# A phasor recurrence with a gated ternary FFN on eight cores: even and odd times apart, scans at even times only

## The chip, the cores and the metric

One Trainium2 chip, eight cores, one program on all. Each core computes one sequence of the batch (512 times of 128 channels) with the same weights; nothing is exchanged. The time is the device time of the slowest core, in microseconds.

## The reference

For each of the 8 sequences x (512 x 128):

```python
xn = layernorm(x)                                  # over the 128 channels, eps 1e-5
k_real = xn @ Wk; v = xn @ Wv                      # 512 x 1024 (16 heads of 64)
k = exp(1j * 10 * k_real)
rotors = exp(1j * t * freqs)                       # t = 0..511, one frequency per channel
out_pos   = real(cumsum(v * rotors) * conj(rotors)) / sqrt(t + 1)
out_assoc = real(cumsum(v * conj(k shifted one time on, 0 at t = 0)) * k) / sqrt(t + 1)
s = (out_pos * gate_pos + out_assoc * gate_assoc) @ Wo        # 1024 -> 128, gates per head
tern(u, w) = (u / (rms(u) + 1e-8)) @ (sign(w) * (abs(w) > 0.5 * mean(abs(w)))).T
g = silu(tern(gelu(tern(xn, w_up)), w_down))                  # 128 -> 512 -> 128
out = x + s * g
```

All in float32.

## The kernel before

**Layout.** Channels lie on the 128 partitions, times along the rows. The 1024 channels are 8 blocks c = 0..7 (`CB`). For a block, the cosine and the sine part (j = 0, 1) of each quantity are 512 long. xn is transposed by TensorE to xnT. keys(c) and values(c) are three products each, in the fp32r type, of a high and a low part (`split_product`, L701 to 708), into two alternating PSUM banks `ps_k` and `ps_v`.

**Keys.** ScalarE's `whole` (L559) rounds the key's turns to whole ones by adding 1.5 * 2^23, VectorE's `fraction` (L309) leaves the rest, and ScalarE's `key_trig` (L565) takes Abs and two Sines: `trig`. The rotors come likewise: `rotor_x` (GpSimd, L221), `rotor_m` (ScalarE, L534), `rotor_r` (VectorE, L316), `rotor_trig` (ScalarE, L540), in five groups of blocks, for 257 times only: the second half of the sequence uses the rotors of the first, in a frame turned by those of time 256.

**Position part.** `copy_v` (ScalarE, L589) copies v times the gate to SBUF; `bind` (GpSimd, L233) or, in blocks 0, 5 and 7 in whole or half, `bind_pos` (VectorE, L321) multiplies it with the rotors. `scan_pos` (VectorE, L341) sums each half of 256 times with TENSOR_TENSOR_SCAN (operand times a row of ones in PSUM, plus the element), for both j: four scans. Between the halves the state is turned by `turn_state` and `carry_state`, on ScalarE in blocks 1 to 6 (L575) and on VectorE in 0 and 7 (L359, L366). `probe_pos` (GpSimd, L250) multiplies the sums with the rotors.

**Associative part.** `bind_assoc` (VectorE, L375) multiplies v, the gate and the trig of the time before; `scan_assoc` (L384) sums 512 times for each j; `probe_assoc` (GpSimd, L260) multiplies with trig. TensorE's `project` (L718) adds both parts, times Wo, to one bank `ps_proj`, still transposed.

**FFN.** `magnitudes` (ScalarE, L606) sums |w|; `thresholds` and `ternary` (VectorE, L395 and L401) make the ternary weights from `is_lt` and `is_gt`. The four `up` products (L739) and `hidden` (Gelu, ScalarE, L598) alternate between two banks, `h_back` and `copy_h` transpose h, `squares` takes its sum of squares, `down` (L753) gives y transposed, which is copied and turned back. `silu` (L624) makes the gate gt.

**Order.** Each engine has its own list of instructions, written out by hand, with semaphores between them. VectorE's (L443 to 530) for block c: first scans of position, bind_assoc(c), fraction(c+2), second scans of block c-1 or c, two assoc scans, and the next bind_pos. ScalarE's `whole` runs three blocks ahead, ahead of `hidden()` in iteration 3 (L658 to 683). SP issues x, then all weights without a wait (L203 to 209); ScalarE issues params (206 KB, with an identity matrix and a row of times). The end (L507 to 530): block 7 is scanned and probed in two parts, its projection added to projT, turned back in two halves, multiplied by gt, added to x and stored.

Of the kernel before, what the change touches and what calls it, by code (L numbers as in the profile page):

```python
# [11 lines left out]
BF16 = mybir.dt.bfloat16  # L23

CORES = 8
P = 128
# [8 lines left out]
RT = L + 1  # L35
GROUP_STARTS = (0, 1, 2, 4, 6, CB)
NB = 5
NV = 3
HALF_C = C // 2
COS, SIN = 0, 1  # L40
WARMERS = (12, 4)
# [10 lines left out]
DVE_BINDS = (2, 0, 0, 0, 0, 1, 0, 1)  # L52

ACT_TURNS = range(1, CB - 1)

IDENT = slice(0, P)
INV_SQRT_T = slice(P, P + TT)  # L60
T_ROW = slice(P + TT, P + TT + RT)
FREQ = slice(T_ROW.stop, T_ROW.stop + CB)
# [4 lines left out]

def need(eng, sem, value):

    if value > 0:  # L70
        eng.wait_ge(sem, value)

def binds_by(engine_makes):

    return np.cumsum([1 if engine_makes(n) else 0 for n in DVE_BINDS]).tolist()

POOL_BINDS = binds_by(lambda n: n < 2)
OWN_BINDS = binds_by(lambda n: n > 0)  # L80
COPIES = POOL_BINDS

def build(nc, x, params, w_k, w_v, w_o, w_up_t, w_down_t, out):
    ctx = ExitStack()
    with ctx:
# [6 lines left out]

        par = sb("par", [P, PARAMS])
        ident, inv_sqrt_t, t_row = par[:, IDENT], par[:, INV_SQRT_T], par[:, T_ROW]
        gate_pos, gate_assoc = par[:, GATE_POS], par[:, GATE_ASSOC]
        xt = sb("xt", [P, TT, DM])
        wk_in, wv_in = sb("wk_in", [P, C]), sb("wv_in", [P, C])
        wo = sb("wo", [P, CB, DM])
        wu_in, wd_in = sb("wu_in", [P, FF]), sb("wd_in", [P, FF])  # L100

# [4 lines left out]
        below = sb("below", [P, 2, FF])  # L106
# [3 lines left out]
        wthr = sb("wthr", [P, 2, 2])  # L110
        ones = sb("ones", [P, P])

# [4 lines left out]
        small = sb("small", [P, 7, TT])  # L117
        half, neg_half, var_eps, rstd, sd, rms, q = (small[:, i, :] for i in range(7))
# [3 lines left out]

# [7 lines left out]
        yT = sb("yT", [P, T])  # L130
        gt = sb("gt", [P, TT, DM])

        freq_turns = sb("freq_turns", [P, CB])
        rot_x = sb("rot_x", [P, CB, RT])
        rot_m = sb("rot_m", [P, CB, RT])
        rot = sb("rot", [P, 2, CB, RT])
        turn_m = sb("turn_m", [P, 2, T])
        turn_r = sb("turn_r", [P, 2, T])
        turn_abs = sb("turn_abs", [P, T])  # L140
        trig = sb("trig", [P, NB, 2, T])
# [78 lines left out]
        def _(pool):  # L220
# [12 lines left out]
            def bind(c):  # L233
# [3 lines left out]
                if not makes:  # L237
                    return
# [600 lines left out]
```

## Time and profile before

| | us |
|---|---|
| median of three runs (95.09 to 95.56) | 95.44 |
| span of the profiled execution, core 1, the slowest | 94.7 |
| span of cores 0, 3, 5, 7 in it | 89.5, 89.1, 89.4, 89.3 |
| span of cores 2, 4, 6 | 92.2, 93.3, 93.4 |
| busy on core 1: VectorE, TensorE, GpSimd, ScalarE | 81.0, 62.0, 59.5, 55.5 |

The profile is of one execution. Durations of neighbouring instructions on an engine overlap by 0.05 to 0.1 us; the distance of two starts is the price that an instruction has in a row of them. DVE is VectorE, ACT ScalarE, POOL GpSimd, PE TensorE, SP SyncE; L356 is line 356 of the kernel before. An idle time stands in brackets with what ended it.

### The profile page before, as it was taken

To read this page: it belongs to the slowest core of one execution; us is meant where nothing else is said; L and a number is where in the kernel's file an instruction comes from. 1 tells how busy PE (TensorE), PEld (TensorE's weight loads), DVE (VectorE), ACT (ScalarE), POOL (GpSimd) and SP (SyncE) were. 2 spreads that over 40 slices of the span, in tenths; PEclk is the share of its full clock that TensorE was granted. 3 is DMA by queue.
4 is the path that set the end of the run, shared out by engine and by line. 5 is a ranking of instruction groups with operands and counts; after the bars stand their busy time and mean duration, and the time that the engine had idled before them with its cause. 6 is when DMAs were issued, how large, how long until landed. Compare 5 with 4: busy or idle time off the path is not lost.

```text
span 94.7 us, 769 instructions; the slowest of 8 cores (89.1 to 94.7 us)
## 1 busy us (share of the span) xinstructions
PE 62.0 (66%) x178; PEld 34.1 (36%) x178; DVE 81.0 (86%) x119; ACT 55.5 (59%) x130; POOL 59.5 (63%) x43
## 2 busy tenths in 40 slices
PE   5930029974075049999000399999999999999730
PEld 1300015852061036463000276474746444442610
DVE  1006699699999999999999999999999999999680
ACT  5112615399999606999920059859999992003800
POOL 2030999316298922999990059879979999693100
PEclk9996555699755555899975555999999999999996
DMA  0979930000000000000000000000000000000003
GB/s 2 213 185 303 293 92 0 0 0 0 0 0 0 0 0 3 3 0 0 0 0 0 0 7 0 0 0 0 0 0 0 0 0 0 0 0 0 0 0 111
DMA packets 3507, 2.87 MB, mean 30 GB/s; under 512 B 176, under 2 KB 2864, under 8 KB 3504
## 3 DMA queue, kind: packets, MB, share of 16 engines
q1 hardware_dynamic: 3360, 2.62, 10.0%
q10 hardware_dynamic: 144, 0.21, 1.1%
q8 instruction: 1, 0.02, 0.1%
q14 instruction: 2, 0.02, 0.1%
HBM read 2.57 MB, written 0.26 MB: 30 GB/s over the span
## 4 chain that ended last, share of the span: by engine, by line
DVE 71%; issue 8%; DMA 7%; PE 4%; ACT 3%; POOL 2%; DVEq 1%; ACTq 0%
DVE pos L356 18%; DVE assoc L387 16%; DVE assoc L381 10%; DMA xt<-x_dram 7%; DVE below L405 5%; DVE xn L458 3%; DVE pos L335 3%; DVE small L415 3%; DVE turn_r L313 2%; DVE rot_m L320 2%; POOL small L282 2%; PE psum L694 2%; DVE pos L435 2%; PE psum L707 1%; DVE assoc L428 1%
## 5 line engine op out<-in xcount | busy, mean ns | idle before, releaser
L258 POOL TENSOR_TENSOR pos<-pos,rot 128x1024 f32<-128x1024 f32 x7 | 15.1, 2160 | 10.8 <-DVE pos L356 10.8
L262 POOL TENSOR_TENSOR assoc<-assoc,trig 128x1024 f32<-128x1024 f32 x7 | 17.3, 2468 | 4.4 <-DVE assoc L387 4.4
L707 PE MATMUL psum<-xnT_hi,wv_hi 128*128 128x512 f32 x8 | 4.6, 571 | 18.1 <-DVE assoc L381 13.8
L387 DVE TENSOR_TENSOR_SCAN assoc<-psum,assoc 128x512 f32<-128x512 f32 x14 | 16.2, 1196 | 0.0
L723 PE MATMUL psum<-pos,wo 128*128 128x512 f32 x32 | 16.0, 629 | 0.0
L723 PE MATMUL psum<-assoc,wo 128*128 128x512 f32 x28 | 13.2, 592 | 0.0
L244 POOL TENSOR_TENSOR pos<-v_sb,rot 128x1024 f32<-128x1024 f32 x5 | 10.9, 2182 | 3.6 <-ACT v_sb L596 3.6
L596 ACT ACTIVATE v_sb<-psum,par 128x512 f32<-128x512 f32 x7 | 4.8, 685 | 11.8 <-PE psum L707 11.7
L356 DVE TENSOR_TENSOR_SCAN pos<-psum,carry,pos 128x256 f32<-128x256 f32 x16 | 11.0, 731 | 0.0
L356 DVE TENSOR_TENSOR_SCAN pos<-psum,pos 128x256 f32<-128x256 f32 x16 | 10.1, 668 | 0.2
L381 DVE SCALAR_TENSOR_TENSOR assoc<-psum,par,trig 128x1022 f32<-128x1022 f32 x8 | 10.0, 1256 | 0.0
L707 PEld LDWEIGHTS psum<-xnT_hi,wv_hi 128*128 128x128 f32 x8 | 1.9, 244 | 20.3 <-DVE assoc L381 15.4
L723 PEld LDWEIGHTS psum<-pos,wo 128*128 128x128 f32 x32 | 6.6, 212 | 6.1 <-issue 4.9
L723 PEld LDWEIGHTS psum<-assoc,wo 128*128 128x128 f32 x28 | 5.3, 190 | 6.3 <-issue 6.0
L694 PE MATMUL psum<-warm_pe 128*128 128x512 bf16 x16 | 6.2, 558 | 1.2 <-DVE warm_pe L443 1.2
L698 PE MATMUL psum<-par,xn 128*128 128x128 f32 x4 | 1.3, 441 | 8.2 <-DVE xn L458 8.2
L448 DVE BATCH_NORM_STATS2 stats<-xt 128x6 f32<-128x128 f32 x4 | 0.9, 280 | 6.7 <-DMA xt<-x_dram 6.7
L313 DVE SCALAR_TENSOR_TENSOR turn_r<-turn_m,psum 128x512 f32<-128x512 f32 x8 | 5.4, 676 | 0.9 <-ACT turn_m L563 0.9
L563 ACT ACTIVATE turn_m<-psum 128x512 f32<-128x512 f32 x8 | 4.7, 582 | 1.8 <-PE psum L707 1.8
L707 PE MATMUL psum<-xnT_hi,wk_hi 128*128 128x512 f32 x8 | 4.6, 569 | 0.6 <-DVE turn_r L313 0.6
L569 ACT ACTIVATE turn_abs<-turn_r 128x512 f32<-128x512 f32 x8 | 4.9, 617 | 0.0
L571 ACT ACTIVATE trig<-turn_r 128x512 f32<-128x512 f32 x8 | 4.9, 616 | 0.0
(102 smaller groups left out, 144.9 us busy)
## 6 DMA issues: line engine op xcount, KB each, us to landing
wk_in<-w_k_dram SPq DMA_DIRECT2D x2, 256.0 KB, 7.7
wv_in<-w_v_dram SPq DMA_DIRECT2D x2, 256.0 KB, 8.1
wo<-w_o_dram SPq DMA_DIRECT2D x1, 512.0 KB, 9.7
xt<-x_dram SPq DMA_DIRECT2D x1, 256.0 KB, 7.1
wu_in<-w_up_t_dram SPq DMA_DIRECT2D x1, 256.0 KB, 7.3
wd_in<-w_down_t_dram SPq DMA_DIRECT2D x1, 256.0 KB, 8.9
out_dram<-res SPq DMA_DIRECT2D x2, 128.0 KB, 1.8
par<-params_dram ACTq DMA_DIRECT2D x1, 206.5 KB, 4.5
```

The costliest lines, as they stand in the source:

```text
L244: nc.gpsimd.tensor_tensor(frames(pos[:, n, :, :]), v.unsqueeze(1).broadcast_to((P, 2, 2, L)), rotors(c), ALU.mult).then_inc(s_bind_pool, 1)
L258: nc.gpsimd.tensor_tensor(rows, rows, rotors(c), ALU.mult).then_inc(s_pprobe, 1)
L262: nc.gpsimd.tensor_tensor(assoc[:, c % NB, :, :], assoc[:, c % NB, :, :], trig[:, c % NB, :, :], ALU.mult).then_inc(s_aprobe, 1)
L313: nc.vector.scalar_tensor_tensor(turn_r[:, c % 2, :], turn_m[:, c % 2, :], ROUND, ps_k[c % 2], ALU.subtract, ALU.subtract).then_inc(s_r, 1)
L356: nc.vector.tensor_tensor_scan(pos[:, c % NB, j, at], ps_ones[:, 0:L], pos[:, c % NB, j, at], start, ALU.mult, ALU.add).then_inc(s_psecond ...
L381: nc.vector.scalar_tensor_tensor(assoc[:, c % NB, :, 1:T], ps_v[c % 2][:, 1:T].unsqueeze(1).broadcast_to((P, 2, T - 1)), gate_assoc[:, c:c ...
L387: nc.vector.tensor_tensor_scan(assoc[:, c % NB, j, :], ps_ones, assoc[:, c % NB, j, :], 0.0, ALU.mult, ALU.add).then_inc(s_ascan, 1)
L569: nc.scalar.activation(turn_abs[:, :], turn_r[:, c % 2, :], ACT.Abs).then_inc(s_abs, 1)
L571: nc.scalar.activation(trig[:, n, SIN, :], turn_r[:, c % 2, :], ACT.Sin, scale=-SIN_SCALE)
L694: nc.tensor.matmul(ps_proj, warm_pe[:, 0:P], warm_pe[:, :], start=True, stop=True)
L707: last = nc.tensor.matmul(out, w[w_part][:, c * P:(c + 1) * P], xnT[x_part][:, :], start=(n == 0), stop=(n == 2))
L723: last = nc.tensor.matmul(ps_proj, wo[:, c, :], sums[:, c % NB, j, :], start=(c == 0 and sums is pos and j == COS), stop=(c == CB - 1 and ...
```

## The change

Even and odd times are kept apart: rows hold the 256 even times, then the 256 odd ones; x is loaded as pairs of times (1 KB pieces), and SP waits for it before it issues any weight. The scans run over the even times only, with the odd element of the step before and the even one as the two things added per step. Odd sums of the associative part are the even sum plus the odd term (`sum_odd`). In the position part the odd output is the even sum in the odd time's frame; the odd time's own term, v times 1, is brought in by TensorE as the product of xn with Wv * gate * Wo (`own_term`, `project_own`), for which Wv is also loaded transposed (512 KB more) and Wo is multiplied by the gate (`wog`). Rotors are made for all 512 times, so no state is turned. The ternary weights come from ScalarE's Sign and one VectorE operation. The FFN works in one PSUM bank. The identity and the row of times are made on the core (affine_select, iota). `down` gives y not transposed. The last block is projected straight into the banks in which projT is turned back.

```diff
+ROTOR_GROUPS = ((0, 1), (1, 2), (2, 4), (4, 6), (6, 8))
...
 # SyncE
+            sp.dma_start(xt[:, :, :].rearrange("p (q e) j -> p q (e j)", q=2), x.rearrange("(q p e) j -> p q (e j)", q=2, e=2)).then_inc(s_x, 16)
+            sp.wait_ge(s_x, 16)
...
 # GpSimd
+            def bind_even(c):
+                pool.wait_ge(s_copy, c + 1)
+                pool.wait_ge(s_rot, group_of(c) + 1)
+                nc.gpsimd.tensor_tensor(pos_s[:, c % NS, :, :], v_even[:, c % NV, :].unsqueeze(1).broadcast_to((P, 2, L)),
+                                        rot[:, c, :, 0:L], ALU.mult).then_inc(s_bind, 1)
...
+            nc.gpsimd.tensor_tensor(spare, half, neg_half, ALU.pow)
             pool.wait_ge(s_veps, 1)
             nc.gpsimd.tensor_tensor(rstd, var_eps, neg_half, ALU.pow).then_inc(s_rstd, 1)
+            nc.gpsimd.tensor_tensor(sd, var, half, ALU.pow).then_inc(s_sd, 1)
             v_low(0)
+            bind_even(0)
             for c in range(CB):
+                if c == 0:
+                    v_low(1)
+                    pool.wait_ge(s_wo, 16)
+                    nc.gpsimd.tensor_tensor(wog[:, :, :], wo[:, :, :], gate_pos.unsqueeze(2).broadcast_to((P, CB, DM)), ALU.mult).then_inc(s_wog, 1)
+                probe_pos(c)
+                if c + 1 < CB:
+                    bind_even(c + 1)
                 if c == CB - 1:
                     pool.wait_ge(s_hms, 1)
                     nc.gpsimd.tensor_tensor(h_rms[:, 1, :], h_rms[:, 0, :], half, ALU.pow).then_inc(s_hroot, 1)
+                    probe_begin(c)
+                else:
                     probe_assoc(c)
...
 # VectorE
+            def rotor_r(c):
+                dve.wait_ge(s_rn, c + 1)
+                nc.vector.scalar_tensor_tensor(rot_r[:, c, :], t_row[:, :], freq_turns[:, c:c + 1], rot_n[:, c, :], ALU.mult, ALU.subtract).then_inc(s_rr, 1)
...
+            def bind_odd(c):
...
+                need(dve, s_pscan, 2 * c)
+                nc.vector.tensor_tensor(ps_pos, ps_v[c % 2][:, L:T].unsqueeze(1).broadcast_to((P, 2, L)), rot[:, c, :, L:T], ALU.mult).then_inc(s_bodd, 1)
+
+            def scan_pos(c):
+                dve.wait_ge(s_bodd, c + 1)
+                dve.wait_ge(s_bind, c + 1)
                 for j in (COS, SIN):
+                    row = pos_s[:, c % NS, j, :]
+                    nc.vector.tensor_tensor_scan(row[:, 1:L], ps_pos[:, j, 0:L - 1], row[:, 1:L], row[:, 0:1], ALU.add, ALU.add).then_inc(s_pscan, 1)
...
+            def sum_odd(c):
+                dve.wait_ge(s_ascan, 2 * (c + 1))
+                nc.vector.tensor_tensor(assoc[:, c % NP, :, ODD, :], ps_assoc, assoc[:, c % NP, :, EVEN, :], ALU.add).then_inc(s_asum, 1)
...
+            def ternary(n):
+                dve.wait_ge(s_wthr, 1)
+                dve.wait_ge(s_sign, n + 1)
+                w_out = (wu[:, :], wd[:, :, :].rearrange("p a j -> p (a j)"))[n]
+                nc.vector.scalar_tensor_tensor(w_out, h[:, n, :], wthr[:, n:n + 1], ps_ff, ALU.is_gt, ALU.mult).then_inc(s_wq, 1)
...
+            rotor_r(0)
             dve.wait_ge(s_x, 16)
...
             for c in range(CB):
+                scan_pos(c)
+                bind_assoc(c)
+                if c + 2 < CB:
                     fraction(c + 2)
+                scan_assoc(c)
                 if c + 1 < CB:
+                    bind_odd(c + 1)
+                sum_odd(c)
+                if c in (0, 1):
+                    rotor_r(c + 6)
+                if c == 1:
+                    own_low()
                 if c == 2:
+                    threshold()
+                    ternary(0)
+                    ternary(1)
+            probe_end(CB - 1)
             dve.wait_ge(s_hroot, 1)
...
 # ScalarE
             for c in range(CB):
-                if c + 3 < CB:
-                    whole(c + 3)
+                if c + 2 < CB:
+                    whole(c + 2)
+                if c in (0, 1):
+                    rotor_n(c + 6)
+                if c == 3:
+                    hidden(0)
                 if c + 2 < CB:
                     copy_v(c + 2)
+                if c == 0:
+                    rotor_trig(2)
+                if c == 1:
+                    own_high()
+                    magnitudes(0)
+                    magnitudes(1)
+                if c == 3:
+                    hidden(1)
+                    hidden(2)
+                    hidden(3)
+                    nc.scalar.activation(warm[:, :], warm[:, :], ACT.Silu)
                 if c + 2 < CB:
                     key_trig(c + 2)
+                if c == 1:
+                    rotor_trig(3)
+                if c == 2:
+                    sign(0)
+                    sign(1)
+                    rotor_trig(4)
...
 # TensorE, in iteration 3
+                if c == 3:
+                    up(0)
+                if c:
+                    project_assoc(c - 1)
...
+                if c == 3:
+                    up(1)
                 if c + 4 < CB:
                     keys(c + 4)
                 if c == 3:
+                    up(2)
+                if c < CB - 1:
+                    project_pos(c)
...
                 if c == 3:
                     up(3)
```

Not shown: `rotor_n` (ScalarE, turns rounded to an integer tile), bind_assoc in an even and an odd instruction, own_high and own_low (the product's two parts), `back`, `last_pos` and `last_assoc` (the last block's products, 128 columns each), and probe_begin and probe_end on the first and second 128 even and odd times. `probe_pos` writes to a tile of its own with the sums as a broadcast input. In `silu` and `projT` the order is turned: projT is copied first.

## Rows read from the trace of the kernel before

**Rows 1.** The head of the page

```profile
span 94.7 us, 769 instructions; the slowest of 8 cores (89.1 to 94.7 us)
```

**Rows 2.** The page: busy time by engine; the chain of waits by engine and line

```profile
PE 62.0 (66%) x178; PEld 34.1 (36%) x178; DVE 81.0 (86%) x119; ACT 55.5 (59%) x130; POOL 59.5 (63%) x43
...
DVE 71%; issue 8%; DMA 7%; PE 4%; ACT 3%; POOL 2%; DVEq 1%; ACTq 0%
...
DVE pos L356 18%; DVE assoc L387 16%; DVE assoc L381 10%; DMA xt<-x_dram 7%; DVE below L405 5%; DVE xn L458 3%; DVE pos L335 3%; DVE small L415 3%; DVE turn_r L313 2%; DVE rot_m L320 2%; POOL small L282 2%; PE psum L694 2%; DVE pos L435 2%; PE psum L707 1%; DVE assoc L428 1%
```

**Rows 3.** Timelines (start us, us, engine, line, operation) of the start: core 1, then core 3

```profile
7.80 0.87 DVE L448 BATCH_NORM_STATS2 stats<-xt 128x6 f32<-128x128 f32 x4 [6.68 <-DMA xt<-x_dram]
...
18.05 0.60 ACT L563 ACTIVATE turn_m<-psum 128x512 f32<-128x512 f32 x1 [1.78 <-PE psum L707]
...
4.38 0.87 DVE L448 BATCH_NORM_STATS2 stats<-xt 128x6 f32<-128x128 f32 x4 [3.26 <-DMA xt<-x_dram]
...
11.53 0.60 ACT L563 ACTIVATE turn_m<-psum 128x512 f32<-128x512 f32 x1 [0.69 <-PE psum L707]
```

**Rows 4.** VectorE's timeline, core 1: the lap of block 4

```profile
57.68 1.24 DVE L356 TENSOR_TENSOR_SCAN pos<-psum,pos 128x256 f32<-128x256 f32 x2
58.84 1.25 DVE L381 SCALAR_TENSOR_TENSOR assoc<-psum,par,trig 128x1022 f32<-128x1022 f32 x1
60.02 0.67 DVE L313 SCALAR_TENSOR_TENSOR turn_r<-turn_m,psum 128x512 f32<-128x512 f32 x1
...
61.91 2.30 DVE L387 TENSOR_TENSOR_SCAN assoc<-psum,assoc 128x512 f32<-128x512 f32 x2
64.14 0.72 DVE L335 SCALAR_TENSOR_TENSOR pos<-psum,par,rot 128x512 f32<-128x512 f32 x1
```

**Rows 5.** Timeline of VectorE and of GpSimd around 29.5 us

```profile
29.54 2.37 DVE L415 TENSOR_SCALAR small<-small 128x4 f32<-128x4 f32 x1
...
29.52 2.35 POOL L262 TENSOR_TENSOR assoc<-assoc,trig 128x1024 f32<-128x1024 f32 x1 [0.41 <-DVE assoc L387]
```

**Rows 6.** GpSimd's groups by line and shape: count, busy us, mean ns

```profile
L262 POOL TENSOR_TENSOR assoc<-assoc,trig 128x1024 f32<-128x1024 f32 x7 | 17.3, 2468 | 4.4 <-DVE assoc L387 4.4
L258 POOL TENSOR_TENSOR pos<-pos,rot 128x1024 f32<-128x1024 f32 x7 | 15.1, 2160 | 10.8 <-DVE pos L356 10.8
...
L247 POOL TENSOR_TENSOR pos<-v_sb,rot 128x512 f32<-128x512 f32 x2 | 2.4, 1187 | 0.0
...
L286 POOL TENSOR_TENSOR small<-mean_var,small 128x4 f32<-128x4 f32 x1 | 1.0, 1011 | 0.0
```

**Rows 7.** ScalarE's timeline, core 1: end of key_trig(5), load, first two Gelus

```profile
57.55 0.62 ACT L571 ACTIVATE trig<-turn_r 128x512 f32<-128x512 f32 x1
58.07 0.61 ACT L573 ACTIVATE trig<-turn_abs 128x512 f32<-128x512 f32 x1
58.70 1.28 ACT L602 ACT_TABLE_LOAD   x1
59.99 1.27 ACT L602 ACTIVATE h<-psum,small 128x512 f32<-128x512 f32 x2
```

**Rows 8.** TensorE's timeline, core 1: up at the low and high clock, project

```profile
56.41 0.63 PE L743 MATMUL psum<-wu,xnT_hi 128*128 128x512 f32 x1
...
60.25 1.88 PE L723 MATMUL psum<-assoc,wo 128*128 128x512 f32 x4
...
62.44 0.40 PE L743 MATMUL psum<-wu,xnT_hi 128*128 128x512 f32 x1
```

**Rows 9.** Timelines of ScalarE and VectorE, core 1: the end

```profile
86.83 1.15 ACT L628 ACTIVATE gt<-psum,h_rinv 128x128 f32<-128x128 f32 x4 [6.27 <-DVE h_rinv L512]
87.84 1.28 ACT L631 ACTIVATE gt<-gt,par 128x128 f32<-128x128 f32 x4
...
86.65 1.36 DVE L428 TENSOR_TENSOR_SCAN assoc<-psum,assoc 128x256 f32<-128x256 f32 x2
...
91.97 0.42 DVE L530 TENSOR_TENSOR res<-res,xt 128x256 f32<-128x256 f32 x1
```

More of the change, by code:

```diff
@@ L49 @@
 HALF_PI = np.pi / 2
[L52 to L62, printed above, removed]
+INV_SQRT_T = slice(0, TT)
+FREQ = slice(TT, TT + CB)
 GATE_POS = slice(FREQ.stop, FREQ.stop + CB)
@@ L71, in need, with group_of, build @@
         eng.wait_ge(sem, value)
[L74 to L84, printed above, removed]
+def group_of(c):
+    return sum(start <= c for start, _ in ROTOR_GROUPS) - 1
+def build(nc, x, params, w_k, w_v, w_v_t, w_o, w_up_t, w_down_t, out):
     ctx = ExitStack()
@@ L105, in build @@
         xnT = [sb(f"xnT_{part}", [P, T], F32R) for part in ("hi", "lo")]
-        below = sb("below", [P, 2, FF])
+        own = [sb(f"own_{part}", [P, DM], F32R) for part in ("hi", "lo")]
         wu = sb("wu", [P, FF], F32R)
@@ L116, in build @@
         mean, var = mean_var[:, :, 0], mean_var[:, :, 1]
-        small = sb("small", [P, 7, TT])
-        half, neg_half, var_eps, rstd, sd, rms, q = (small[:, i, :] for i in range(7))
+        small = sb("small", [P, 8, TT])
+        half, neg_half, var_eps, rstd, sd, rms, q, spare = (small[:, i, :] for i in range(8))
         warm = sb("warm", [P, 1])
@@ L739, in up, with project_assoc @@
-            def up(i):
-                if i >= 2:
-                    pe.wait_ge(s_gelu, i - 1)
+                    last = nc.tensor.matmul(ps_proj, wog[:, c, :], pos[:, c % NP, j, :], start=(c == 0 and j == COS), stop=False)
+                last.then_inc(s_ppos, 1)
+            def project_assoc(c):
+                pe.wait_ge(s_aprobe, c + 1)
+                for j in (COS, SIN):
+                    last = nc.tensor.matmul(ps_proj, wo[:, c, :], assoc[:, c % NP, j, :, :].rearrange("p e l -> p (e l)"), start=False, stop=(c == CB - 2 and j == SIN))
+                last.then_inc(s_passoc, 1)
+                return last
@@ new lines, in own_term, with project_own @@
+            def own_term():
+                pe.wait_ge(s_wvt, 16)
+                pe.wait_ge(s_wog, 1)
+                for c in range(CB):
+                    last = nc.tensor.matmul(ps_ff[:, 0:DM], wvt[:, c, :], wog[:, c, :], start=(c == 0), stop=(c == CB - 1))
+                last.then_inc(s_own, 1)
+            def project_own():
+                pe.wait_ge(s_ownlo, 1)
+                for w_part, x_part in ((0, 0), (0, 1), (1, 0)):
+                    nc.tensor.matmul(ps_proj[:, L:T], own[w_part][:, :], xnT[x_part][:, L:T], start=False, stop=False)
@@ new lines, in last_pos, with last_assoc @@
+            def last_pos(part):
+                c = CB - 1
+                for e in (EVEN, ODD):
+                    at = e * L + part * P
+                    for j in (COS, SIN):
+                        nc.tensor.matmul(ps_out[part][:, e, :], pos[:, c % NP, j, at:at + P], wog[:, c, :], start=False, stop=False, skip_group_check=True)
+            def last_assoc(part):
+                c = CB - 1
+                pe.wait_ge((s_begin, s_end)[part], 1)
+                for e in (EVEN, ODD):
+                    for j in (COS, SIN):
+                        last = nc.tensor.matmul(ps_out[part][:, e, :], assoc[:, c % NP, j, e, part * P:(part + 1) * P], wo[:, c, :], start=False, stop=(j == SIN), skip_group_check=True)
+                last.then_inc(s_out, 1)
```

606 lines of the change are left out of this document (217 added, 389 removed).

## The prediction

> **What bounds the kernel now.** I read the head of the page first, with the list of cores. The time is the slowest core's, and the cores differ by 5.6 us, 89.1 to 94.7 [rows 1]. Then the page's busy line and the chain of waits: VectorE works 81.0 of 94.7 us and carries 71% of the chain [rows 2]. The timelines of the start show where the cores part: the first BATCH_NORM row stands at 7.80 us on core 1 and at 4.38 on core 3, both times behind the load of x, and the first turn_m (L563, the end of keys(0)) at 18.05 and 11.53 [rows 3]. The 6.5 us between those explain the 5.6 us of span. After it both cores run VectorE almost without a gap: on core 1 from 18.05 to the end of the last scan at 88.0 [rows 9]. A lap of one channel block costs 6.46 us, from 57.68 to 64.14 [rows 4]. The tail, 88.0 to 92.39 [rows 9], and the store to 94.7 complete the span.
>
> I forecast three pieces of this profiled execution: the start to the first turn_m (18.05 us), the loop (69.95), the tail (4.4) with 2.3 of store. The measured median, 95.44, stands 0.74 above the 94.7 of the span; I add that at the end.
>
> **The start.** SP issues x and waits for it. On core 3 x was there at 4.4, with params and all weights in flight beside it [rows 3]; alone, and with params 14 KB instead of 206 KB (28 floats in each of 128 rows), I take 3.5, an estimate a little under the best row. The price: the first half of w_k is issued some 2.4 us later. If it then takes what x took on core 3 it is there by 8, ahead of xn. But VectorE now makes rotor_r(0) ahead of the BATCH_NORMs, and this waits for ScalarE's rotor_n, so that they begin at 4.4, not 3.5: the early load gives core 3 nothing and core 1 its 3.4 us. After that core 3 needs 7.15 us to turn_m [rows 3]. rotor_r(1) (0.6) now stands before xn, the pow's warm-up takes 0.7 off the first one, and `sd` (1.0) holds the shared port where rotor_x (0.6) did. I take 7.5 and so 11.9 on every core: **6.15 us less** than core 1 now. Bounds: 10.9, if the extra pieces hide, to 14.5, if w_k takes as long as x does on core 1 (7.8 less the 0.7 of the issue, [rows 3]) and is in front. Iota and affine_select have no row; the nearest are GpSimd's tensor operations, 1.0 on 4 elements and 1.2 on 512 [rows 6]; I take 1.2, and zero to 2.5 us of iota cost nothing, as params are awaited anyway; each one beyond that delays the BATCH_NORMs by as much.
>
> **VectorE's lap.** From start to start a scan of 256 costs 0.58 (57.68 to 58.84 for two), one of 512 1.12 (61.91 to 64.14 for two), a 1022-wide bind 1.18; a 512-wide operation is 0.67 to 0.72 long and overlaps the next by 0.07, so 0.6 to 0.66 [rows 4]. Before: four scans of 256, two of 512, one bind of 1022, one fraction: 6.46; in four of the blocks also 0.66 or 1.4 for bind_pos. After: bind_odd 0.6, four scans of 255 (2.34), two assoc binds of 510 and 512 (1.18), fraction 0.59, sum_odd 0.6: **5.3**. A scan with two adds is not in the trace; between the 256-wide add (0.42 long, [rows 9]) and the old scan's 0.58, I take 0.58, as it still feeds each sum back. A write to PSUM by these has no row either; I price it as a write to SBUF. Eight laps: 42.4. To these come k_low 0.6, input_rms 0.45, four rotor_r inside the loop at 0.6, and 1.8 for own_low, the threshold and two ternaries at 0.7: 47.7. The two L405 go, 5% of the chain, nearly 5 us [rows 2]. They were no work of that size: an operation of 128x4 elements (L415) took 2.37, from 29.54, against a GpSimd product of 29.52 to 31.87 [rows 5]. A VectorE operation with a second port waits out a GpSimd one. The same meets rotor_r (two SBUF inputs), probe_end and the small h_rms operation in the tail, each by something between nothing and a whole GpSimd operation, 2.4.
>
> The Trainium skill (DVE: opcode table, instruction layouts, handler registers and perf-mode slots; Datapath and trigger behaviour) says that the built-in scan runs at half throughput, because a result is routed back a stage. By that the scan with two adds costs what the old one did; by the lower bound above, 32 scans at 0.16 less would give back 5 us of work, of which the stalls below would swallow most.
>
> **GpSimd's lap.** bind_even on 512 (L247, mean 1.19), probe_pos on 1024 (L258, 2.16) and probe_assoc (L262, 2.47): 5.8 us, 5.7 with the overlaps [rows 6]. That is more than VectorE's 5.3, and it is now on the path: scan_pos(c+1) waits for bind_even(c+1), which stands behind probe_pos(c) and probe_assoc(c-1). wog adds 2.2 and v_low 1.25 in lap 0.
>
> **ScalarE.** An operation of 512 costs 0.52 from start to start, of 1024, which no row has, between that and twice it; I take 0.95 [rows 7]. turn_state (1 us a lap) and half of copy_v go, but rotors are made for all 512 times: 8 rotor_n (4.2) and 24 x 512 of rotor_trig. More than the total, the order counts: `whole(c+2)` now stands behind the extras of lap c-1, where it was a lap further ahead, and fraction(c+2) waits for it.
>
> **The loop, followed** (hand-offs 0.1 between engines, 0.2 behind TensorE; scan_pos(c) begins at S(c)):
> - To S(0): k_high(1), k_low(1), input_rms, fraction(0) end 14.7; rotor_r(4) waits out bind_even(0) to 15.5; bind_odd(0), fraction(1), rotor_r(5): S(0) = 17.9.
> - Lap 0: whole(2) behind key_trig(1) ends 21.4 and costs VectorE 1.2. GpSimd: v_low(1), wog, probe_pos(0), bind_even(1) from 19.1, with rotor_r(6) between: S(1) = 26.4.
> - Lap 1: GpSimd's 5.7 and rotor_r(7) behind it; S(2) = 33.0.
> - Lap 2: copy_v(3), own_high, two magnitudes, key_trig(3), rotor_trig(3) lie before whole(4), done 37.25; VectorE waits 2.0. Then threshold, Sign, ternary, Sign, ternary in one bank hand over four times: 1.6 idle. S(3) = 43.4.
> - Lap 3: whole(5) at 46.0 (0.3 idle). S(4) = 49.1; VectorE reaches fraction(6) at 51.4.
> - Lap 4: whole(6) stands behind the whole hidden stage. From 46.0: table load 1.3 [rows 7], values(5) and up(0) until 48.05, then four Gelus at 0.6, each waiting for its own `up` (0.85 or 0.47) in the one bank, with project_assoc (1.7), keys(7) and project_pos (1.8) between them on TensorE [rows 8]: last Gelu 55.7; table load (1.28) and warm 0.1, key_trig(5) 1.6, whole 0.5: 59.2. **VectorE idles 7.9 us here.** This is what becomes late next. S(5) = 62.3.
> - Laps 5 to 7: GpSimd starts probe_assoc(4) at 62.4 and is bound from there: S(6) = 68.2, S(7) = 73.9, last sum_odd 78.05.
> The loop: 78.05 - 11.9 = 66.15, **3.8 less**. As a cross-check: 47.7 of work and the idle pieces, 17 to 18.
>
> The Trainium skill (ScalarE: Activation LUTs; What ACT_TABLE_LOAD costs) puts a drain of 1.38 us on top of each load's 1.28. The trace disagrees: load at 58.70, Gelu at 59.99 [rows 7]. By that page the two loads would add 2.8 and the time would be 91.4; I go by the row.
>
> **The tail.** GpSimd is behind: probe_pos(7) until 78.4, probe_end waits it out (79.0), pow 1.0, probe_begin 1.3 until 81.3; the h_rms operation waits that out too, 81.6 for h_rinv; silu and gate 2.2, two multiplies and two adds 1.7 [rows 9]: 85.6. Before, the same stretch took 4.4, now 7.55: **3.15 more**. TensorE's down (sixteen products of 128 are four of 512, 0.85 each by [rows 8]: 3.4), project_assoc(6) 1.7, the back pairs 0.6 and sixteen last products 3.4 end at about 85 as well, the last eight of them behind probe_begin; dropping projT's add and the last transposes is swallowed. The own term is 8 products of 128 and 3 of 256 on TensorE in laps 0 and 1, beside idle time. The store remains 2.3.
>
> Sum: 94.7 - 6.15 - 3.8 + 3.15 = 87.9; with 0.74, **88.6**.
>
> **The rivals.**
> - *The hidden stage doesn't stall so long* (TensorE warm, Gelu's load hidden, products in the gaps): GpSimd's lap then bounds throughout. Laps 0 to 3 as above, lap 4 at 5.7 instead of 13.2: 88.6 - 7.5 + 2 for GpSimd's backlog = 83.5 (82 to 85.5). For it: TensorE runs these products at 0.47 a pair where its clock is up [rows 8]. Against: before had two banks and whole(6) ahead of it. 0.17.
> - *Slower: GpSimd's lap.* New operands (bind_even half-wide, a broadcast row against a 4-dimensional one) and blocks by rotor_r. The means vary little; if each of the three operations costs 0.25 more, seven laps of 6.45 give 5.2 more: 93.8. The sign turns at 5.7 + 6.8 / 7 = 6.7 us a lap; if bind_even costs as much as a whole 1024 (2.2), as it may if the row counts and not the element, the lap is 6.8 and the time 96.3. 0.07.
> - *The load does nothing*: the weights, issued 2.4 later, hold keys(0) on the slow cores to 15 us. Then 91.7. Against: on core 3 x was there at 4.4 with params and all weights beside it [rows 3]. 0.08.
> My forecast itself: 0.48 (87 to 90.5).
>
> The likeliest is 88.6. The range reaches into both neighbours: 84.0 to 93.3. A difference within 0.5% is what a measurement here can't tell from none: 0.03. Slower by more 0.06, faster 0.91.
>
> **What would show it.** BATCH_NORM at 4.2 to 5 us and turn_m within 11 to 13 on all cores, whose spans agree within 2 us. scan rows of 255 at 0.65 to 0.75 long. VectorE's busy time about 60 us, its longest wait fraction(6) behind ScalarE (5 to 9 us). GpSimd busy most of the laps 5 to 7, with VectorE waiting for bind_even. The L405 rows gone, and none of 2.3 in place of it; a h_rms row behind probe_begin. I am wrong if turn_m still comes at 15 to 18 on some core, if the scan with adds is faster, or if ScalarE isn't what fraction(6) waits for.

## The result, and the profile after

The changed kernel takes 97.0 to 98.5 us in five runs, median 97.98; the kernel before, beside it, 95.1 to 95.8, median 95.47. The ratio is 1.020 (95% interval 1.013 to 1.027): **slower, by about 2%** (the interval leaves open whether it is 2% or a little less), where 7% less was forecast. In some executions one or more pairs of neighbouring cores show a lower mean granted clock of TensorE than they do in others (for the changed kernel 0.77 to 0.83, not 0.85 to 0.89); all five of these had such a pair, and below, executions without one are called undisturbed and compared with one another.

The page of the changed kernel, core 7, as long as core 0: head, busy time, the granted clock by slice, the chain of waits.

```profile
span 95.1 us, 865 instructions; the slowest of 8 cores (90.8 to 95.1 us)
...
PE 72.0 (76%) x237; PEld 42.6 (45%) x237; DVE 63.3 (67%) x113; ACT 56.3 (59%) x107; POOL 57.5 (60%) x42
...
PEclk9999589965599999888757888875558888888887
...
PE 45%; DVE 20%; POOL 10%; issue 10%; ACT 8%; DMA 3%; DVEq 0%; ACTq 0%; POOLq 0%
```

VectorE's busy time fell from 81.0 [rows 2] to 63.3 us, as the change intends, but the span did not. The chain of waits, 71% VectorE before, is 45% TensorE now. The saving has become idle time, most of it in two places. VectorE's timeline of the changed kernel, core 0 (start us, us, operation; in brackets the idle time before and what ended it):

```profile
60.70 0.69 DVE L246 SCALAR_TENSOR_TENSOR turn_r<-turn_m,psum 128x512 f32<-128x512 f32 x1 [8.55 <-ACT turn_m L401]
...
63.66 1.38 DVE L261 TENSOR_TENSOR_SCAN pos_s<-psum,pos_s 128x255 f32<-128x255 f32 x2
...
79.72 0.69 DVE L280 TENSOR_TENSOR assoc<-psum,assoc 128x512 f32<-128x512 f32 x1
...
81.21 1.23 DVE L365 TENSOR_SCALAR h_rms<-h_rms 128x4 f32<-128x4 f32 x1
82.47 0.18 DVE L367 RECIPROCAL h_rinv<-h_rms 128x4 f32<-128x4 f32 x1
90.82 0.42 DVE L373 TENSOR_TENSOR res<-psum,gt 128x256 f32<-128x256 f32 x1 [8.18 <-PE psum L613]
...
92.28 0.42 DVE L375 TENSOR_TENSOR res<-res,xt 128x256 f32<-128x256 f32 x1
```

The first line is fraction(6), waiting for ScalarE's `whole(6)`: 8.55 us, where the forecast had 7.9. The sixth shows what the forecast lacked: h_rinv is made at 82.47, yet the first multiply of the output waits, idle for 8.18 us, for TensorE's last projection. What ScalarE did meanwhile, changed kernel, core 0:

```profile
46.48 1.28 ACT L434 ACT_TABLE_LOAD   x1
48.79 0.69 ACT L434 ACTIVATE h<-psum,small 128x512 f32<-128x512 f32 x1 [1.02 <-PE psum L577]
...
52.20 0.69 ACT L434 ACTIVATE h<-psum,small 128x512 f32<-128x512 f32 x1 [2.47 <-PE psum L577]
...
56.42 0.69 ACT L434 ACTIVATE h<-psum,small 128x512 f32<-128x512 f32 x1 [1.94 <-PE psum L577]
57.13 1.28 ACT L501 ACT_TABLE_LOAD   x1
...
60.09 0.58 ACT L401 ACTIVATE turn_m<-psum 128x512 f32<-128x512 f32 x1
```

And TensorE's queue from there on, changed kernel, core 0, then the same operations on core 4:

```profile
66.40 0.80 PE L533 MATMUL psum<-xnT_hi,wv_hi 128*128 128x512 f32 x1 [2.04 <-DVE psum L269]
...
67.84 3.55 PE L555 MATMUL psum<-assoc,wo 128*128 128x512 f32 x4
71.22 2.27 PE L549 MATMUL psum<-pos,wog 128*128 128x512 f32 x4
...
79.47 4.44 PE L593 MATMUL psum<-wd,hT 128*128 128x128 f32 x32
83.74 2.28 PE L555 MATMUL psum<-assoc,wo 128*128 128x512 f32 x4
...
89.47 2.31 PE L613 MATMUL psum<-wo,assoc 128*128 128x128 f32 x16
```

```profile
66.77 3.53 PE L555 MATMUL psum<-assoc,wo 128*128 128x512 f32 x4
70.14 1.88 PE L549 MATMUL psum<-pos,wog 128*128 128x512 f32 x4
...
77.06 3.73 PE L593 MATMUL psum<-wd,hT 128*128 128x128 f32 x32
80.63 1.88 PE L555 MATMUL psum<-assoc,wo 128*128 128x512 f32 x4
...
85.53 1.95 PE L613 MATMUL psum<-wo,assoc 128*128 128x128 f32 x16
```

From 66.40 to 91.78 core 0's TensorE has only two gaps, 0.68 and 0.77 us. The two cores do the same queue at two rates. The windows view (us; busy time of the engines; PEclk the mean granted clock) shows the clock, core 0, then core 4:

```profile
60.00:66.00 6.00, 2.65 (x11) 1.28 (x9) 5.30 (x9) 5.29 (x13) 2.18 (x1) 0.73 0.00 0
66.00:72.00 6.00, 5.60 (x9) 2.96 (x10) 5.44 (x10) 2.03 (x5) 6.00 (x5) 0.54 0.00 0
72.00:80.00 8.00, 7.32 (x23) 3.69 (x22) 7.23 (x12) 2.62 (x7) 8.00 (x5) 0.81 0.00 0
```

```profile
60.00:66.00 6.00, 1.33 (x6) 1.00 (x7) 6.00 (x11) 4.46 (x10) 3.25 (x2) 0.77 0.00 0
66.00:72.00 6.00, 6.00 (x13) 2.78 (x12) 5.41 (x9) 1.94 (x4) 6.00 (x4) 0.66 0.00 0
72.00:80.00 8.00, 7.32 (x44) 5.17 (x42) 7.21 (x12) 2.62 (x7) 8.00 (x5) 1.00 0.00 0
```

On both, TensorE worked only 2.65 and 1.33 of the six us from 60 to 66 (on core 0 it waited 1.72 for ScalarE's copy of h, which stands behind key_trig(6) and so behind fraction(6), and then 2.04 for VectorE's bind_assoc(5)), and for most of the next six it stood near its lower level (1.2 GHz): a project_assoc took 3.5 us. After it core 4 is at the full 2.4 GHz and takes 1.88 for such a project, core 0 has a mean of 0.81 and takes 2.28. The first is the change's own doing; the second adds to it where the queue is the path.

### The profile page after: what moved, and what is told of

Same layout as the page of the kernel before. It is cut to its first block, busy times and chain, and to the rows that moved or that the text cites. A ratio compares the mean times of both kernels' runs of the same rounds, so it can differ in the third digit from the quotient of the medians.

```text
span 95.1 us, 865 instructions; the slowest of 8 cores (90.8 to 95.1 us)
## 1 busy us (share of the span) xinstructions
PE 72.0 (76%) x237; PEld 42.6 (45%) x237; DVE 63.3 (67%) x113; ACT 56.3 (59%) x107; POOL 57.5 (60%) x42
## 4 chain that ended last, share of the span: by engine, by line
PE 45%; DVE 20%; POOL 10%; issue 10%; ACT 8%; DMA 3%; DVEq 0%; ACTq 0%; POOLq 0%
PE psum L555 10%; PE psum L533 9%; PE psum L549 8%; PE psum L593 4%; DVE assoc L276 4%; DVE pos_s L261 3%; POOL pos_s L187 3%; DMA par<-params_dram 3%; PE psum L577 3%; POOL pos L193 2%; PE psum L613 2%; PE psum L606 2%; DVE psum L269 2%; DVE assoc L267 2%; DVE assoc L280 2%
## 5 line engine op out<-in xcount | busy, mean ns | idle before, releaser
L193 POOL TENSOR_TENSOR pos<-pos_s,rot 128x1024 f32<-128x1024 f32 x8 | 19.0, 2369 | 2.0 <-DVE pos_s L261 2.0
L555 PE MATMUL psum<-assoc,wo 128*128 128x512 f32 x28 | 16.9, 736 | 0.0
L549 PE MATMUL psum<-pos,wog 128*128 128x512 f32 x28 | 15.1, 668 | 0.0
L261 DVE TENSOR_TENSOR_SCAN pos_s<-psum,pos_s 128x255 f32<-128x255 f32 x16 | 11.1, 732 | 2.3 <-POOL pos_s L187 2.3
L187 POOL TENSOR_TENSOR pos_s<-v_even,rot 128x512 f32<-128x512 f32 x8 | 10.7, 1334 | 2.6 <-ACT v_even L415 2.6
L276 DVE TENSOR_TENSOR_SCAN assoc<-psum,assoc 128x255 f32<-128x255 f32 x16 | 10.1, 672 | 0.1
L549 PEld LDWEIGHTS psum<-pos,wog 128*128 128x128 f32 x28 | 6.0, 214 | 6.4 <-issue 6.0
L241 DVE SCALAR_TENSOR_TENSOR rot_r<-t_row,freq_turns,rot_n 128x512 f32<-128x512 f32 x8 | 7.5, 953 | 1.0 <-ACT rot_n L380 1.0
L380 ACT ACTIVATE rot_n<-t_row,freq_turns 128x512 int32<-128x512 f32 x8 | 5.4, 711 | 1.1 <-DVE freq_turns L316 1.1
L269 DVE SCALAR_TENSOR_TENSOR psum<-psum,par,trig 128x512 f32<-128x512 f32 x8 | 6.0, 750 | 0.0
```

What stands on the lines that cost most here:

```text
L187: nc.gpsimd.tensor_tensor(pos_s[:, c % NS, :, :], v_even[:, c % NV, :].unsqueeze(1).broadcast_to((P, 2, L)), rot[:, c, :, 0:L], ALU.mult). ...
L193: nc.gpsimd.tensor_tensor(pos[:, c % NP, :, :].rearrange("p j (e l) -> p j e l", e=2), pos_s[:, c % NS, :, :].unsqueeze(2).broadcast_to((P ...
L241: nc.vector.scalar_tensor_tensor(rot_r[:, c, :], t_row[:, :], freq_turns[:, c:c + 1], rot_n[:, c, :], ALU.mult, ALU.subtract).then_inc(s_r ...
L261: nc.vector.tensor_tensor_scan(row[:, 1:L], ps_pos[:, j, 0:L - 1], row[:, 1:L], row[:, 0:1], ALU.add, ALU.add).then_inc(s_pscan, 1)
L269: nc.vector.scalar_tensor_tensor(ps_assoc, ps_v[c % 2][:, L:T].unsqueeze(1).broadcast_to((P, 2, L)), gate_assoc[:, c:c + 1], trig[:, c % N ...
L276: nc.vector.tensor_tensor_scan(row, ps_assoc[:, j, 0:L - 1], row, 0.0, ALU.add, ALU.add).then_inc(s_ascan, 1)
```

## The experiments

**My theory:** ScalarE's order puts whole(6) behind the hidden stage; VectorE, then GpSimd, then TensorE starve, and what TensorE has left over when fraction(6) comes sets the end. **Rivals:** TensorE's sum of work alone is too long, wherever the stall is (the change gives it own_term and 512-wide products); GpSimd's lap bounds; the early x and its small params bring nothing.

**1. whole(6) ahead of the second Gelu.**

```diff
-                if c + 2 < CB:
+                if c + 2 < CB and c != 4:
                     whole(c + 2)
...
                 if c == 3:
+                    whole(6)
                     hidden(1)
```

> The changed kernel, ScalarE's whole(6) moved from behind the hidden stage to between its first and second Gelu. Theory A (ScalarE's order costs the time: fraction(6) stands 8.55 us behind it, and TensorE, which waits for the same lap, then has its work left over for the tail, 8.2 us): that wait goes, bind_assoc(5) waits for key_trig(5) instead until about 61, values(7) starts 4 to 5 us earlier; the last four VectorE operations move up by 4 to 5 us, time 93 to 94. Theory B (TensorE's sum of work alone sets the end): the gap in VectorE's row closes, the end moves by under 1 us, 97 to 98.

Measured: median 91.99, undisturbed 90.7 and 91.0; ratio to the kernel before 0.944 (0.935 to 0.953). The changed kernel without SP's wait for x gave 95.7 on the same chip (experiment 4), and the wait may be worth 0.7 of that (experiment 11): one `whole` of 0.6 us, moved, takes 4.2 to 4.9 us off. VectorE's timeline of this kernel, core 3:

```profile
52.55 0.68 DVE L246 SCALAR_TENSOR_TENSOR turn_r<-turn_m,psum 128x512 f32<-128x512 f32 x1
...
59.88 0.75 DVE L267 SCALAR_TENSOR_TENSOR assoc<-psum,par,trig 128x510 f32<-128x510 f32 x1 [2.32 <-ACT trig L410]
...
64.61 0.69 DVE L246 SCALAR_TENSOR_TENSOR turn_r<-turn_m,psum 128x512 f32<-128x512 f32 x1 [3.32 <-ACT turn_m L401]
...
85.02 0.42 DVE L373 TENSOR_TENSOR res<-psum,gt 128x256 f32<-128x256 f32 x1 [4.33 <-PE psum L614]
```

fraction(6) has no wait now; two smaller ones stand behind it, for key_trig(5) and for whole(7), and the wait for TensorE shrank from 8.18 to 4.33. TensorE's work is the same, so the rival of its sum alone falls.

**2. The two that are late next:** key_trig(5) ahead of the first Gelu, whole(7) ahead of the copies of h, with experiment 1's edit kept.

```diff
                 if c == 3:
+                    key_trig(5)
                     hidden(0)
...
+                if c == 4:
+                    whole(7)
```

> The changed kernel with whole(6) as in e1, key_trig(5) ahead of the first Gelu and whole(7) ahead of the transposes' copies. Theory A: no wait of VectorE over 1 us in laps 4 and 5, the last sum_odd about 4 us earlier than the 80.4 of the changed kernel, time 91 to 92.5. Theory B: 96.5 to 98, all of what VectorE gains stands in its wait before the last multiply.

Measured: median 91.18, and none of the six executions is undisturbed. In the three shortest, 89.3 to 89.6, the lowest mean is 0.857; in the profiled one of them core 0 has 0.83 to 0.79 from 66 us on. There h_rinv comes 4.9 earlier than on the same core in experiment 1 (76.42 for 81.30), but the first multiply of the output only 1.5 (83.17 for 84.72): it waits 6.57 for TensorE. On core 3, at 1.00 from 54 to 80 us, h_rinv comes at 75.69 for 80.51 and the span is 84.0 for 89.2: there VectorE's gain comes through whole. The wait for whole(7) is still 2.39 and 1.60 on these cores.

**3. Is the tail TensorE's?** Of the changed kernel, 4 of the 16 `down` products (the output is then not the reference's).

```diff
-                    for f in range(FB):
-                        last = nc.tensor.matmul(ps_ff[:, b * P:(b + 1) * P], hT[:, f, b * P:(b + 1) * P], wd[:, f, :], start=(f == 0), stop=(f == FB - 1))
+                    last = nc.tensor.matmul(ps_ff[:, b * P:(b + 1) * P], hT[:, 0, b * P:(b + 1) * P], wd[:, 0, :], start=True, stop=True)
```

> The changed kernel with 4 of the 16 products of down left out of no other place: only f = 0 is multiplied, so y is a quarter of the sum. TensorE has 3.3 us less behind project_pos(6). If TensorE's queue sets the tail, all of it comes back: 94.5 to 95. If the tail is set by GpSimd's probe_begin, h_rinv and silu (82.5 + 2.2), as I had it in the prediction, nothing or under 0.7 us comes back.

Measured: undisturbed 92.3 and 92.5, against 95.7 and 95.8 of experiment 4 beside it: 3.3 less, or 2.6 if the wait for x has 0.7 of it. The row of down fell from 3.73 at the full clock (4.44 at 0.81) to 1.06, by 2.7 to 3.4: what TensorE was spared the kernel was spared, while h_rinv did not come earlier (82.88 on core 0, where the changed kernel has 82.47). The tail is TensorE's.

**4. Without SP's wait for x.**

```diff
             sp.dma_start(xt[:, :, :].rearrange("p (q e) j -> p q (e j)", q=2), x.rearrange("(q p e) j -> p q (e j)", q=2, e=2)).then_inc(s_x, 16)
-            sp.wait_ge(s_x, 16)
```

> The changed kernel without SP's wait for x: x and the weights in flight together, as before. If fetching x alone is what brings all cores to a turn_m at 11.5 to 13: some cores' BATCH_NORM goes back to 5.5 to 8, turn_m to 15 to 18 there and the slowest core is 1.5 to 4 us longer, 99 to 101. If the small params do it: BATCH_NORM at 5.3 on all cores, time unchanged within 0.5.

Measured: median 96.92, undisturbed 95.67 and 95.77. Its BATCH_NORMs begin at 4.9 to 6.1 us and its turn_m at 12.3 to 13.8; with the wait these are 5.3 to 5.5 and 12.4 to 13.0, but 5.2 to 6.3 and 12.5 to 14.0 in the profile of experiment 5, which has the wait too: the wait doesn't bring all cores to the same start each time (on the late core rotor_r(0) stands behind the params, awaited until 4.5). The changed kernel with the wait, undisturbed, gave 94.5 to 94.9 on another chip (experiment 5), so the wait is worth about 1 us at most. The start's gain must come mostly from elsewhere; params of 14 KB in place of 206 is the candidate, which no run isolates.

**5. The changed kernel itself on another chip,** beside the next three.

> The changed kernel itself, as the measure for its variants on one chip. Both theories: 96.5 to 98.5, 1 to 3% over the kernel before.

Measured: four of six at 94.5 to 94.9, the others 96.4 and 96.6. The kernel before had one undisturbed run, 96.0, the other six going up to 101.4. Here the change is 1.1 to 1.5 us faster. More rounds on that chip:

> The changed kernel once more, since it came 2.0% behind the kernel before in the first measurement and ahead of it beside the last one. If its loss is in its own order of work: 97 to 98, behind the kernel before. If the loss hung on the TensorE clock that some pairs of cores were granted (0.77 to 0.81 mean in the first measurement, 0.85 to 0.89 in the last): 94.5 to 95.5 where the clock is not lowered, 1 to 1.5% ahead.

Measured: median 96.25 (94.82 to 96.69); the one undisturbed run, 94.82, stands against 96.14 of before, 1.3 less again. The changed kernel's time hangs on the clock that TensorE gets, core by core within one execution: spans of 90.8 at 0.886 and of 95.1 at 0.801. Undisturbed, it gains 1.1 to 1.6%, not 7%. With lower clocks on some pair, both kernels here are longer, the changed one 96.1 to 96.7 and the one before 98.1 to 101.4 (pairs at 0.75 to 0.79). In the first measurement all executions of the changed kernel had such pairs, while the profiled one of the kernel before had no core under 0.81: the 2% set the one against the other, and are not what the edit costs by itself. Why every execution of the first measurement had such pairs stays open.

**6. The early x alone, in the kernel before.**

```diff
+            sp.wait_ge(s_x, 16)
```

> The kernel before with one line added: SP waits for x before it issues the weights; params stay at 206 KB. If x alone is what brings it in early: BATCH_NORM at 3.6 to 4.5 on all cores, keys(0) not held by w_k, the slowest core at 89 to 90.5 us of span and the time 91 to 93, 3 to 4.5 us less. If the early half of the start came from the small params, or if w_k then comes late: 94.5 to 96.

Measured: the one undisturbed run 93.53, 2.5 under the 96.0 beside it (one run against one). BATCH_NORM comes at 4.3 to 5.4 on all cores (7.80 on the slow core of [rows 3]), turn_m at 12.4 to 14.6: with the wait the cores still differ by 2.2 us there. That is more than the 0.7 of experiment 11, in a kernel whose params are small; whether the params are the reason isn't shown.

**7. Sign alone, in the kernel before:** threshold once, two Signs into the two banks, one VectorE operation for each ternary.

```diff
+            def signs():
+                act.wait_ge(s_wthr, 1)
+                for n in range(2):
+                    nc.scalar.activation((ps_b, ps_a)[n], (wu_in, wd_in)[n][:, :], ACT.Sign).then_inc(s_below, 1)
```

> The kernel before with the ternary weights alone made as in the change (Sign on ScalarE into two free banks, one VectorE operation each, one threshold). If the two is_lt operations, 4.8 us in which VectorE waits out GpSimd, were on the path: VectorE's laps move up by 3 to 4 us from there on, 92 to 93. If the wait only moves to another instruction or Sign loads a table, under 1 us.

Measured: 92.25 to 92.63, 3.5 us less than the one undisturbed 96.0 of the kernel before, all four undisturbed. The rows behind Sign on VectorE, core 7:

```profile
L405 DVE SCALAR_TENSOR_TENSOR wu<-h,wthr,psum 128x512 fp32r<-128x512 f32 x1 | 0.7, 747 | 1.7 <-ACT psum L611 1.7
L405 DVE SCALAR_TENSOR_TENSOR wd<-h,wthr,psum 128x512 f32<-128x512 f32 x1 | 0.7, 742 | 0.0
```

Alone, this one edit is worth more than the whole change. There is no table load beside these rows, nor in the changed kernel.

**8. Sign and early x together, in the kernel before.**

> The kernel before with the two small parts alone: SP waits for x, and Sign makes the ternary weights. If both gains stand on the same chain of VectorE they add: 96.0 less 2.5 (b1) less 3.5 (b2), 90 to 90.8. If the start's gain is eaten by the next wait (v or GpSimd): 91.5 to 92.5.

Measured: undisturbed 91.57, once. Beside experiment 7's 92.5, about 0.9 of x's 2.5 is left; its turn_m still comes from 11.2 to 14.1 by core, and the slowest core sets the time. One run does not make that a size.

**9. More of ScalarE's order put right.** Experiment 2, and the rotors of blocks 3 and 4 made ahead of copy_v, the ternaries moved behind the first operations of block 3.

```diff
+                if c in (1, 2):
+                    rotor_trig(c + 2)
...
-                if c == 1:
-                    rotor_trig(3)
...
-                    rotor_trig(4)
...
                 scan_pos(c)
+                if c == 3:
+                    ternary(0)
                 bind_assoc(c)
+                if c == 3:
+                    ternary(1)
```

> e2 with rotor_trig(3) ahead of copy_v(3), rotor_trig(4) ahead of copy_v(4), and the two ternaries behind scan_pos(3) and bind_assoc(3). Theory A (ScalarE's order, up to whole(7), leads): fraction(4) moves up by 1.3 to 1.7, whole(7) by 2.5, the end by 2 to 2.5 us against e2, 87 to 88.5 where TensorE's clock is not lowered. Theory B (TensorE's continuous work from 53 us on leads by then): under 0.8 us against e2.

Measured: **84.89** (84.59 to 85.08), 9.8 less than the changed kernel beside it and 11.6% under the 96.0 of before. All four are undisturbed, with spans of 81.1 to 83.2. Every product is the changed kernel's; the order on two engines is all that differs. TensorE's timeline, core 0, and the window of 60 to 66 us:

```profile
60.46 1.88 PE L560 MATMUL psum<-assoc,wo 128*128 128x512 f32 x4
...
69.10 3.73 PE L598 MATMUL psum<-wd,hT 128*128 128x128 f32 x32
...
77.57 1.95 PE L618 MATMUL psum<-wo,assoc 128*128 128x128 f32 x16
```

```profile
60.00:66.00 6.00, 5.33 (x20) 2.89 (x19) 5.97 (x10) 4.35 (x11) 4.25 (x2) 1.00 0.00 0
```

The same queue that took 25.4 us (66.40 to 91.78) takes 19.8 (59.68 to 79.52). TensorE was at work for 5.32 of the six us ahead of it, and its clock was 1.00 all through it, where the changed kernel had 0.54 and then 0.81. Against core 0 of the changed kernel the span is 12.2 shorter: 6.7 by the queue's earlier start and 5.5 by its clock; against core 4 (span 90.8, queue from 65.33 to 87.48) 7.9: 5.65 by the start and 2.3 by the clock. So some 2.3 of the 5.5 go with the stall, and the other 3.2 with the mean of 0.81 that core 4 did not have.

**10. What bounds that version?** It with 4 of 16 down products (output not the reference's):

> e5 with only f = 0 of down multiplied, 4 of its 16 products, so y is not the whole sum. TensorE ends last in e5's tail (VectorE waits 4.0 for its last products). If its queue sets the end in e5 too: 2.0 to 2.7 less of its 2.8 us of work, as pa(6) waits for GpSimd until 72, 82.3 to 83. If GpSimd's tail does, under 0.7.

Measured: 83.26 (83.02 to 83.76), 1.6 less, short of either theory's number. VectorE's timeline says why, core 3:

```profile
74.67 0.18 DVE L369 RECIPROCAL h_rinv<-h_rms 128x4 f32<-128x4 f32 x1
77.27 0.42 DVE L375 TENSOR_TENSOR res<-psum,gt 128x256 f32<-128x256 f32 x1 [2.42 <-ACT gt L456]
```

The output now waits for ScalarE's gate. TensorE had ended some 1.6 us behind the other branch (laps, h_rms, silu); these are the two ends that my tail set side by side.

**11. That version without SP's wait for x.**

> e5 without SP's wait for x. In the changed kernel the small params and rotor_r(0) ahead of the BATCH_NORMs already put these at 5.0 to 5.2, so if x beside the weights lands by 5 on most cores: BATCH_NORM at 5 to 6.1, the slowest core later by up to 1, time 85 to 86. If x alone is worth what it was forecast to be: 88 or more.

Measured: 85.55 (85.26 to 85.87), 0.66 more than experiment 9, measured at another time on the same chip: turn_m at 13.0 to 14.0 on six cores, where no core of experiment 9 is behind 12.8. The wait is worth about that here.

## Why the prediction was wrong, step by step

**The start (right in kind, 0.9 short).** BATCH_NORM at 5.3 to 5.5 on all cores, turn_m at 12.4 to 13.0, for 11.9: 5.2 gained on the slow core, not 6.15. x landed 2.8 to 2.9 us after its issue at 0.8, so by about 3.7; the BATCH_NORMs waited behind rotor_r(0) until 5.29, as named, but that began at 4.62. The spread of the cores is down to 0.6 us here, but their spans still differ by 4.3 (90.8 to 95.1), by TensorE's clock, where I had 2. The Signs' hand-offs cost 1.5 us of idle time, as forecast (1.6).

**The loop (right in its order, 1.4 short).** From 12.83 to 80.41 it is 67.6 against 66.15 forecast and 69.95 before. scan_pos began at 18.98, 27.44, 33.89, 43.88, 49.46, 63.66, 69.84, 75.69; by hand 17.9, 26.4, 33.0, 43.4, 49.1, 62.3, 68.2, 73.9. At scan_pos(0) the 1.1 us are the start's 0.9 and little else. What was forecast as "rotor_r(4) waits out bind_even(0)" is there: it took 1.54, with bind_even from 15.36 to 16.64, and the rows behind it gave back what that cost beyond its price. Changed kernel, core 0:

```profile
15.36 1.28 POOL L187 TENSOR_TENSOR pos_s<-v_even,rot 128x512 f32<-128x512 f32 x1 [2.86 <-ACT v_even L415]
...
15.65 1.54 DVE L241 SCALAR_TENSOR_TENSOR rot_r<-t_row,freq_turns,rot_n 128x512 f32<-128x512 f32 x1
```

The Trainium skill (SBUF — State Buffer; Who interferes with whom) has it that a VectorE instruction with two SBUF inputs contends with a GpSimd one that reads SBUF. The row agrees: 1.54 for an operation that takes 0.74 where GpSimd is idle (at 18.31). The loop's own loss comes later. The last Gelu ends at 57.1, not 55.7; its `up` ran in a stretch (48 to 54) with a mean clock of 0.67, and on core 4, which had 0.87 there, fraction(6) comes 1.1 earlier. A lap of GpSimd is 5.86, of 5.7; the rival of its lap is out. From scan_pos(7) to the last sum_odd it takes 4.7, for 4.15: bind_assoc 1.43 for 1.18, each pair of scans 1.30 for 1.17. These are the scans on the page of the changed kernel, then on that of the kernel before:

```profile
L261 DVE TENSOR_TENSOR_SCAN pos_s<-psum,pos_s 128x255 f32<-128x255 f32 x16 | 11.1, 732 | 2.3 <-POOL pos_s L187 2.3
...
L276 DVE TENSOR_TENSOR_SCAN assoc<-psum,assoc 128x255 f32<-128x255 f32 x16 | 10.1, 672 | 0.1
```

```profile
L356 DVE TENSOR_TENSOR_SCAN pos<-psum,carry,pos 128x256 f32<-128x256 f32 x16 | 11.0, 731 | 0.0
L356 DVE TENSOR_TENSOR_SCAN pos<-psum,pos 128x256 f32<-128x256 f32 x16 | 10.1, 668 | 0.2
```

Two adds cost what a product and an add did. What costs 0.06 us more is a start value read from a tile (`carry` before, the row's first element now) in place of a constant 0. In a row such a scan is 0.65, the others 0.58 to 0.59. I had read 0.58 off a pair without a start value and used it for all 32, 16 of which have one: 1.1 us of work.

**The tail (the step that failed).** From the last sum_odd to the last add it took 12.3 us, for 7.55 forecast and 4.4 before. The branch that I summed, probe_end, h_rms, gate, did not run over: h_rinv was there at 82.6 for 81.6, 2.2 us behind the last sum_odd, where I had 3.55. The other, in half a sentence ("end at about 85 as well"), was the bound: TensorE's last product ended at 91.78. At full rate the queue of 19.8 us from 66.40 would have ended at 86.2, so 1.2 of the miss is its start and length (0.77 of it a wait for ScalarE's copy of projT, for which my sum had nothing), and 5.5 its clock, of which core 4 shows 2.3 as well. I had priced the tail's products at their fastest rows [rows 8] behind a stall that I had myself forecast at 7.9 us, and had not followed TensorE's queue through laps 5 to 7 as I did VectorE's.

**What lies around the span.** I added 0.74; for both kernels a profiled execution's own time stands 1.8 to 2.2 above its slowest span. My sum of pieces missed by 8.4 in the profiled execution (96.96): start 0.9, loop 1.4, tail 4.7, store 0.1, this 1.1. In an undisturbed execution (94.92, core 5, experiment 5) it is 6.3: start 1.2, loop 1.7, tail 2.1, store 0.2, this 1.0. The tail is the largest miss in both, but without the pairs at 0.81 it is a third of the whole, and the time would still lie above my range.

**The rivals.** *No long stall* comes near what the change could have had, 84.9 once the order was mended, for 83.5 forecast (its own terms, 88.6 - 7.5 + 2, give 83.1). That is in part luck: GpSimd's lap does not bound throughout there, as VectorE still waits 3.29 us for whole(7) on core 0 and the output 4.01 for TensorE. *Sign loads a table*: none. *GpSimd's lap*: no. *The load does nothing*: little shows with SP's wait alone (0.7 here; 2.5 in the kernel before, one run against one), so that rival was nearer to the truth on the edit than I was, though the start came out. The side that came true, slower, came by a path that I gave no rival: TensorE as the bound.

ScalarE's table loads went as the rows said: the first ran at 46.48 to 47.76, and warm followed the second at 58.42, 0.01 behind its end. The Trainium skill (ScalarE: Activation LUTs; What ACT_TABLE_LOAD costs) has 1.38 us of drain on top; the trace doesn't show it. By that figure the loop would have been about 1.7 longer, an estimate: twice 1.38, less the 1.02 us for which the first Gelu waited for its `up` anyway; my 2.8 had left this out.

## What to carry to other kernels

When a change takes much of the work off the engine that bounds (here 81.0 to 63.3 us), follow the *other* queues by hand from the stall to the end, each to its last instruction, and set all the ends side by side; the one given half a sentence is the one that sets the time. Here a stall on VectorE cost twice, as TensorE starved behind it: its queue came late, and at a lower clock. Before giving up such a change, move the one small instruction that others wait for (here 0.6 us of ScalarE) ahead of the block of work that hides it: here one such move was worth 4 us and more, and that one with a few of its kind 9.8.

## What the runs showed of the hardware

- The granted clock behind a stall (the stretches are this document's cuts, not the chip's): TensorE busy for 2.65 us from 60 to 66, then a mean of 0.54 from 66 to 72, a product group at 3.55 us in place of 1.88. In experiment 9, busy for 5.33 from 60 to 66, it stood at 1.00 from 54 to 80. One pause is not like the other: in that version core 0 was busy for 3.22 of the six us from 42 and had 0.72 in the next six, core 3 for 3.37 and kept 1.00.
- A mean clock of 0.81, between the two levels, held over 20 us of continuous work on core 0 and stretched all rows alike (2.28 for 1.88, 4.44 for 3.73), while core 4 had 1.00. It came to pairs of neighbouring cores, in some executions and not in others. In the changed kernel's first profile cores 0, 1, 6 and 7 had it from 72 to 80 us, cores 2, 3 and 4 had 1.00. The version with the shortest time had it in none of four executions.
- An operation of VectorE on 128x4 elements, beside a product of GpSimd, cost 1.23 us (81.21), and the pow on as many on GpSimd itself 1.03: in a tail these are not small.
- A VectorE scan of 255 or 256 elements takes 0.67 us with a constant as its start value and 0.73 with one from a tile, with two adds (672 and 732 ns) as with a product and an add (668 and 731).
- The wait of VectorE and GpSimd for one another goes both ways: beside a rotor_r that had begun at 25.43, the bind_even of 25.61 took 1.73 us on GpSimd in place of 1.27, and beside that of 32.99 the probe_assoc of 33.18 took 2.84 in place of 2.36.
